# Copying the weights and token numbers out of a gathered row buffer early, so that the buffer can be loaded again

**Profiler page.** One profiled execution on the slowest core, in us unless ns is written; L12 is line 12 of the kernel. 1 busy time (PEld: TensorE's weight loads), 2 busy tenths in 40 slices (PEclk: granted clock), 3 DMA queues, 4 the chain that ended last, 5 costly groups with the idle time before them and its releaser, 6 DMA issues.

```text
span 496.4 us, 6253 instructions
## 1 busy us (share of the span) xinstructions
PE 344.1 (69%) x1874; PEld 281.0 (57%) x1874; DVE 262.9 (53%) x968; ACT 165.6 (33%) x345; POOL 207.1 (42%) x230
## 2 busy tenths in 40 slices
PE   5879778796876978695776567887776776776000
PEld 4566557675756766563455356666676676676000
DVE  8678548656565545554673333543442542554471
ACT  2624326442524334311322232434343442442000
POOL 2000740656554554663567244336434334336300
PEclk9999859969596877976979587989898998999555
DMA  7799940121101010010210021112112121142599
GB/s 192 241 413 408 418 150 22 51 68 38 49 31 49 30 46 25 21 37 7 60 53 9 3 75 54 54 39 74 51 61 64 42 66 55 34 171 98 201 374 297
DMA packets 36320, 52.54 MB, mean 106 GB/s; under 512 B 4970, under 2 KB 28621, under 8 KB 34240
## 3 DMA queue, kind: packets, MB, share of 16 engines
q1 hardware_dynamic: 29632, 41.43, 24.0%
q0 software_dynamic: 6656, 10.72, 6.5%
HBM read 22.95 MB, written 33.16 MB: 113 GB/s over the span
## 4 chain that ended last, share of the span: by engine, by line
PE 36%; DVE 21%; DMA 12%; another core or an unknown queue 11%; issue 8%; ACT 6%; SPq 2%; POOL 1%; DVEq 0%; POOLq 0%; ACTq 0%
PE bank L769 10%; DMA rows<-places 8%; DVE hid_lo L1343 6%; PE bank L626 3%; DMA pair_late<-shares 3%; PE bank L777 3%; PE bank L571 2%; PE bank L608 2%; PE bank L589 2%; PE bank L556 2%; DVE yo L1356 2%; PE bank L564 2%; SPq L382 1%; DVE rt_lo L1238 1%
## 5 line engine op out<-in xcount | busy, mean ns | idle before, releaser
L498 POOL DMA_INDIRECT places<-xs,spot x128 | 125.1, 977 | 147.6 <-issue 111.9
L519 POOL DMA_INDIRECT shares<-yo,row_tokens x80 | 78.7, 984 | 108.8 <-DVE yo L1356 87.3
L1343 DVE SCALAR_TENSOR_TENSOR hid_lo<-bank,hid_hi 128x384 fp32r<-128x384 f32 (+1 forms) x96 | 56.0, 602 | 19.3 <-ACT hid_hi L979 10.8
L1238 DVE TENSOR_TENSOR rt_lo<-bank,rt_hi 128x384 fp32r<-128x384 f32 (+1 forms) x24 | 14.4, 602 | 92.7 <-ACT rt_hi L971 77.5
L979 ACT ACTIVATE hid_hi<-bank 128x384 fp32r<-128x384 f32 (+1 forms) x96 | 50.4, 529 | 24.5 <-PE bank L769 19.4
L777 PE MATMUL bank<-ident,rows 128*128 128x128 f32 x80 | 15.6, 320 | 41.1 <-DMA rows<-places 41.1
L769 PE MATMUL bank<-rt_hi,w_hi 128*128 128x384 f32 (+1 forms) x96 | 40.5, 421 | 4.2 <-issue 2.6
L769 PE MATMUL bank<-rt_hi,w_lo 128*128 128x384 f32 (+1 forms) x96 | 37.8, 394 | 0.0
L769 PE MATMUL bank<-rt_lo,w_hi 128*128 128x384 f32 (+1 forms) x96 | 37.7, 392 | 0.0
L769 PE MATMUL bank<-hid_hi,w_hi 128*128 128x384 f32 (+1 forms) x96 | 37.3, 389 | 0.0
L777 PEld LDWEIGHTS bank<-ident,rows 128*128 128x128 f32 x80 | 9.9, 157 | 48.4 <-DMA rows<-places 48.2
(11 more groups left out here) (157 smaller groups left out, 687.5 us busy)
## 6 DMA issues: line engine op xcount, KB each, us to landing
shares<-zeros SPq DMA_DIRECT2D x8, 1024.0 KB
pair_late<-shares SPq DMA_DIRECT2D x6, 1024.0 KB, 8.0
places<-empty SPq DMA_DIRECT2D x8, 720.0 KB, 9.1
xs<-in_L_attn_x_dram SPq DMA_DIRECT2D x8, 512.0 KB, 5.1
out_dram<-xs SPq DMA_DIRECT2D x8, 512.0 KB, 6.1
rows<-places SPq DMA_DIRECT2D x16, 216.0 KB
rows<-places SPq DMA_DIRECT2D x8, 288.0 KB
w<-L_ffn_experts_inter_dram SPq DMA_DIRECT2D x8, 256.0 KB, 7.4
```

Source lines behind the costliest of these rows:

```text
L498: g.indirect_dma_start(out=places, out_offset=bass.IndirectOffsetOnAxis(ap=spot[:, b.n, k, t:t + 1], axis=0), in_=xs[:, b.n, t, :], in_off ...
L519: g.indirect_dma_start(out=shares, out_offset=bass.IndirectOffsetOnAxis(ap=row_tokens[:, c % KEPT, k:k + 1], axis=0), in_=yo[:, c % KEPT, ...
L1238: return v.tensor_tensor(out, x, hi.bitcast(F32), ALU.subtract)
L1343: v.scalar_tensor_tensor(out=lo, in0=bank[2 + i][:, 0:n], scalar=0.0, in1=hi.bitcast(F32), op0=ALU.max, op1=ALU.subtract).then_inc(h_lo_re ...
```

**Old kernel.**

- median of three runs: 498.5 us
- the profiled execution's own time: 498.06 us
- its span, first to last instruction: 496.4 us
- PE busy in the span: 344.1 us (69%)
- DVE busy: 262.9 us (53%)
- POOL busy: 207.1 us (42%)
- ACT busy: 165.6 us (33%)
- mean granted TensorE clock: 0.838 of full speed

**Task.**

```python
x = x + attention(layernorm(x), w_qkv, w_out)
logits = layernorm(x) @ W_router.T + b_router
weights = softmax(logits); top 2 are kept
for each expert e: its first 1280 tokens, in order
    h = relu(tokens @ experts_inter[e])          # 128 -> 512
    o = (h @ experts_out[e]) * weight of the token
    x[token] += o
```

**Modification.** A second small tensor, `row_weights`, is added. DVE's `split_rows` of a chunk now also copies the chunk's weights and token numbers out of `rows`, and then raises a new semaphore, `tags_kept`. `weigh_out` reads the weights from `row_weights` and copies nothing. SP's load of chunk c waits for `tags_kept` of chunk c-4 in place of `yo_ready` of chunk c-4. The wait for the scatter of chunk c-8 (`shared`), which guards the token numbers' buffer, moves with the copy from `weigh_out` to `split_rows`; there a wait for `yo_ready` of chunk c-4 is added, which guards `row_weights`.

```diff
+        row_weights = sb("row_weights", [P, RING, BIG])
...
+        tags_kept = sem("tags_kept")
...
             for c in range(CHUNKS):
                 m, e = divmod(c, E)
-                wait(sp, yo_ready, c - RING + 1)
+                wait(sp, tags_kept, c - RING + 1)
...
                 low(rt_hl[1][:, w, 0:n], bank[w][:, 0:n], rt_hl[0][:, w, 0:n]).then_inc(rt_lo_ready, 1)
+                m, e = divmod(c, E)
+                r, q, t = c % KEPT, c % RING, SPLIT[m]
+                wait(dve, shared[r], BASE[m] * ON_QUEUE)
+                wait(dve, yo_ready, c - RING + 1)
+                v.tensor_copy(row_weights[:, q, 0:t].rearrange("p (t a) -> p t a", a=1), rows[:, q, 0:t, D + e:D + e + 1])
+                v.tensor_copy(row_tokens[:, r, 0:t],
+                              rows[:, q, 0:t, D + E + e:D + E + e + 1].rearrange("p t a -> p (t a)").bitcast(I32)
+                              ).then_inc(tags_kept, 1)
...
-                wait(dve, shared[r], BASE[m] * ON_QUEUE)
                 dve.wait_ge(y_turned, c + 1)
-                v.tensor_copy(row_tokens[:, r, 0:t],
-                              rows[:, q, 0:t, D + E + e:D + E + e + 1].rearrange("p t a -> p (t a)").bitcast(I32))
+                dve.wait_ge(tags_kept, c + 1)
                 v.tensor_tensor(yo[:, r, 0:t, :], bank[7][:, 0:t * P].rearrange("p (t d) -> p t d", d=D),
-                                rows[:, q, 0:t, D + e:D + e + 1].to_broadcast([P, t, D]), ALU.mult).then_inc(yo_ready, 1)
+                                row_weights[:, q, 0:t].rearrange("p (t a) -> p t a", a=1).to_broadcast([P, t, D]),
+                                ALU.mult).then_inc(yo_ready, 1)
```

**Effect.** The kernel now needs 9.5% less time.

The changed kernel takes **447.65 us** (median of ten runs, 445.81 to 458.05) and the kernel before, beside it, 497.52 (ten runs, 490.42 to 501.07): a ratio of 0.9055, 95% interval 0.9004 to 0.9107. The forecast was 443 with a range of 439 to 455. The time lies in the range, 4.65 us over the forecast.

What follows compares the result with a forecast made beforehand. PE's waits for rows, held by yo's late release of the buffers, bound the kernel. From 498.06 us, 55.0 were to go (41.1 waits, about 3.4 matmul overhang, 10.5 lowered clock), giving 443 us, range 439 to 455.

Steps and rivals of the forecast that it cites:

- The bound, and the release that sets it: PE's 20 waits for rows, 41.1 us, go once SP's loads no longer wait for yo of chunk c-4.
- The clock, 10.5 us: Rounds 3 to 21: 10.5 us of lowered PE clock, counted as gained when the waits go.
- The rival in which it keeps dropping: PE's clock keeps dropping without the waits, so the 10.5 us stay: 453.5 us; chance 0.12.
- The copies and the moved waits, 0: DVE's added copies and moved waits for the scatter and yo cost 0 on the path that sets the end.
- The rival of the shared port: DVE's two copies each wait for a 0.97 us POOL issue, making DVE rounds 5.4 us: 449 us; chance 0.08.
- The length of a round: PE's rounds without the wait: 6.45 us in rounds 3 to 7, then 5.69, 5.01, and 4.91 in rounds 10 to 21.
- The sum of the rounds, 101.9 us: PE's rounds 3 to 21 at full clock and without waits for rows take 101.9 us together.
- 387 was the sign of being right: Round 22 starts near 387 us, in place of 442.51, if the prediction is right.
- the 5.5 that the prediction had set as its bound: The prediction is wrong if the twelve late rounds stay over 5.5 us.
- costed the scatters by DVE's wait for them and by POOL's own total: DVE's moved wait costs 0; rival: POOL's 80 slower scatters become the bound, 493 to 519 us, chance 0.03.
- The rival of the stage's start: Some loads fall among unnamed waits ahead of 280 us: given nothing, but a few us either way; no own chance.
- The start, 285.6, and the rest, 55.6: Round 3 can start at 285.59 us; from round 22 on all is as before, 55.6 us.

Runs made afterwards that it cites:

- experiment 1: Changed kernel with only SP's wait put back to yo of chunk c-4, copies and moved waits kept: 494.51 us, ratio 0.9971 to the kernel before.
- experiment 3: Kernel before, with nine matmuls that nothing reads in each of PE's 20 waits for rows: 487.36 us, ratio 0.9833.
- the fifth buffer: Kernel before with a fifth row buffer, each load waiting for yo of chunk c-5, no added copies: 445.91 us, ratio 0.8939.
- second execution: Second profiled execution of the same changed kernel, nothing altered: 451.09 us.
- the three with one scatter a chunk: Changed kernel with one scatter a chunk: 433.73 us; the same with POOL fillings of 0.96 us for the scatters left out: 437.17; with longer fillings: 441.90.
- first execution: First profiled execution of the changed kernel, nothing altered: 456.96 us.
- the kernel without data: Changed kernel with all token numbers out of bounds, so scatters are issued but move nothing: 448.77 us, ratio 0.9065.
- a pause: Changed kernel with one 0.98 us POOL filling behind the scatters of each chunk but the last two: 442.06 us, ratio 0.8889.
- both with the split 3, 3, 4: Chunks' tiles split 3, 3, 4 in place of 4, 3, 3: changed kernel 445.56 us; kernel before with a fifth row buffer 446.11 us.

**Why the prediction was right, and where it was off.**

- **The bound, and the release that sets it:** right. PE's 41.1 us went with SP's new wait and came back with the old one (experiment 1). One reading was off without harm: chunk 4's load left 0.58 us behind the end of its `yo`, as the later ones do; 1.2 us counts from that instruction's start.
- **The clock, 10.5 us:** right in kind, its size shown only as 5 to 12 us, with 6.3 in the rounds themselves (experiment 3). The rival in which it keeps dropping is out: 0.98 and 0.97 over the 19 rounds, with one drop in each. The prediction counts the old drops as one in two or three rounds; in the kernel before they come in anything from one round to five.
- **The copies and the moved waits, 0:** right as far as it shows: DVE waits for neither `shared` nor `yo_ready` in any row of its waits, undisturbed rounds are no longer than with the fifth buffer, and experiment 1 ties with before. The rival of the shared port is out: held for a whole issue, a copy begun in one would on average wait for half of its 0.97 us; it took 0.20, and 0.16 outside. The row that spoke against it, the copy at 450.68, was the typical one. By the Trainium skill's rule (SBUF — State Buffer, section "SBUF: two separate sides") an issue keeps a DVE instruction in a two-port mode out for its whole length; the copies begun 0.17 to 0.49 us into an issue took 0.16 us, so the measurement decides against reading it that way for these copies. (DVE's 3.19 us held one copy already, so two that stall make 3.9 and not 4.1.)
- **The length of a round:** right to 0.06 us. Undisturbed, the steps are 6.4, 5.63, 4.96 and 4.85 us where 6.45, 5.69, 5.01 and 4.91 were taken, and 19 of them take 100.6 us in place of 101.9.
- **The sum of the rounds, 101.9 us:** this term was mis-sized. In the changed kernel the rounds took 109.8 and 110.5 us, and round 22 started at 397.1 and 396.6 where 387 was the sign of being right. Of the twelve late rounds nine took 4.85 us in the second execution, but with the disturbed ones their mean is 5.6 us in the first and 5.7 in the second, over the 5.5 that the prediction had set as its bound. The prediction had PE itself as what is late next, and costed the scatters by DVE's wait for them and by POOL's own total; both stayed clear. What POOL's issuing does to the releases of others had no term. Nor could the rows of the 19 rounds have shown it: before, POOL had its pauses there. They came from the 7.36 us of a round, and went with it: at 4.85 us, 3 x 1.28 = 3.84 leave 1 us, and nothing where chunks of four tiles are still to be scattered.
- **The rival of the stage's start** had the piece that was missing. It gave the unnamed waits ahead of 285 us a few us, and only there. In the kernel before, the longest of them is a late start too: the matmul that chunk 0's `yt` reads ended at 266.22, ACT was free at 272.44, and `yt` started 7.22 us later. POOL had issued the token rows' 18 last scatters without a pause from 254.0 to 276.8 us (ACT's and POOL's timeline of the kernel before):

```profile
279.66 0.59 ACT L985 COPY yt<-bank 128x512 f32<-128x512 f32 x1 [7.22 <-remote]
```

```profile
275.78 0.97 POOL L498 DMA_INDIRECT places<-xs,spot  x1 [0.30 <-issue]
```

Counted in the same way, every profile of this study has 13 to 17 us of late starts between 250 and 285 us, beside the same 18 issues, and so have the three with one scatter a chunk, in which nothing is late behind 285. So the trace of the kernel before did show late starts beside a POOL without pauses; the prediction didn't ask what POOL did there, nor where its other pauses would go. No run took these early issues away, so that they have the same cause is argued, not tested.

- **The start, 285.6, and the rest, 55.6:** 287.3 and 59.9 in the first execution, where the last two `yt` were late as well (7.9 us); 286.1 and 54.5 in the second. The start lies between 278.4 and 287.8 in the profiled executions, without a link to the change.

By the sums, 456.96 - 443 is 1.7 + 7.9 + 4.3, and 451.09 - 443 is 0.5 + 8.6 - 1.1. At a time near the median there is only the kernel without data to read (447.99): its rounds are 7.4 us over and its start 2.4 under the forecast. With most of the late releases taken out by a pause, the same change takes 442.06 us, within 1 us of the sum; in its profile (441.87) a start 2.5 us early, which is chance, stands against rounds and rest that are 1.3 us over.

That 447.65 lies in the range is in part luck: the range's upper end was made for the dropping clock and for copies held by POOL, and neither came. The time is even nearest the 449 of the copies' rival, whose sign, rounds near 5.4 us with PE waiting for DVE, isn't there.

**What to carry to other kernels.**

A buffer is free when its last reader is done, so a small copy of what the late readers need can move a load by whole rounds, for a price that hid here. When that takes a wait off the bound, look at what had a pause because of the wait: here POOL lost its pauses, and a queue that had never been late by its own sum made others late. A stretch in which every engine looks idle and the releaser is "remote" is then the place to look, and a pause on the engine that issues is a cheap test. If such waits stand in the trace before the change, even in another stage, ask what every engine did beside them.

**What the runs showed of the hardware that was not expected.**

- While POOL issued indirect DMAs back to back (0.97 us each, 0.30 us between), ACT started up to 7.6 us after PE's matmuls had ended, by the profile's modelled ends, in the changed kernel. Stretches of 7.4 to 12.5 us without a pause had it, and up to 2.4 us stood beside shorter ones of four issues with about half a us between them; the same count of scatters with a pause in each round of three tiles had next to none. It needs no data to move, and memory fillings on POOL don't do it. Which link is late, PE's signal or ACT's sight of it, stays open, as does the reason: no row shows it and no experiment here took it apart.
- It isn't the stretch alone: in the last rounds POOL issued without a pause for 12 to 16 us in the kernel before and in both with the split 3, 3, 4, and the last `yt` was on time. There the stretch had begun less than 6 us ahead of that `yt`; but in the run without data one that was due 3.1 us into such a stretch came 1.2 us late, so this is no rule.
- Of DVE's copies that began during an issue of POOL, those longer than 0.2 us ended with the issue, as the one at 320.74 did; those begun earlier in an issue took the usual 0.16.
